# A product per head from exponentials scaled in place, and 20 gate and up units between the score matmuls

### Which function is being tuned?

```python
xn = _layernorm(x, axis=-1)
w = (xn @ W.T).reshape(Bb, Tt, HEAD, DIM_HEAD).transpose(0, 2, 1, 3)   # 16 heads of 128
q, k, v = _rms_norm(w, g1), _rms_norm(w, g2), _rms_norm(w, g3)
att = jnp.einsum('bhid,bhjd->bhij', q, k) / sqrt_d
score = jax.nn.softmax(att, axis=-1) + jax.nn.softmax(att, axis=-2)
s = jnp.einsum('bhij,bhjd->bihd', score, v).reshape(Bb, Tt, C) @ W
fuse = silu((xn @ w_gate) * s_gate) * ((xn @ w_up) * s_up)
x = x + s * silu((fuse @ w_down) * s_down)
```

### What was edited?

Each row of E is scaled in place, E * (f_bc + rS), and one set of 32 matmuls makes the result. Rows 0 to 10 of head h - 1 are scaled and multiplied in head h, rows 11 to 15 in head h + 1. In the room of the other 32 matmuls, one gate and up unit runs in each of heads 1 to 15 (EARLY is 20); five more run behind the last head. An early unit's silu is made from an Exp on ScalarE and four operations on VectorE. The sums-only exponentials go back into their PSUM bank. The main loop of gate and up starts at unit 20, and its outputs, weights and the weights ws lie elsewhere in SBUF. The order in which ws and wgu are loaded follows that. The core of the diff:

```diff
+        LATE_ROWS = 5
+        EARLY = 20
+        LATE_Y = (0,) * 5 + (2,) * 5 + (0,) * 14
+        MAIN_Y = (0,) * 14 + (3, 3, 3, 1, 1, 1, 1, 3, 3, 3)
+        FILL = (3,) * 5 + (1,) * 5 + (3,) * 4 + (0,) * 10
...
             def y_matmul(h, m):
-                row, n = divmod(m % 32, 2)
+                row, n = divmod(m, 2)
+                if n == 0:
+                    t.wait_ge(sem["z_set"], 16 * h + row + 1)
...
+            def early_matmul(u, m):
+                blk, half = divmod(u, 2)
+                up, k = divmod(m, 16)
+                pofs = early_bank(u) + 512 * up
+                if m == 0:
+                    t.wait_ge(wgu_ld[wgu_place(blk)], 16 * wgu_loads(blk))
+                    if u <= 15:
+                        t.wait_ge(sem["cs_copied"], u + 1)
+                    if u >= 1:
+                        t.wait_ge(sem["early_clamped"], u if u <= 15 else u - 2)
+                elif m == 16 and u >= 1:
+                    t.wait_ge(sem["early_fused"], u if u <= 15 else u - 2)
...
                     if h >= 1:
-                        for m in range(y_before(s), y_before(s + 1)):
+                        for m in range(fill, fill + FILL[s]):
+                            early_matmul(h - 1, m)
+                        fill += FILL[s]
+                    if h >= 2:
+                        for m in range(late, late + LATE_Y[s]):
+                            y_matmul(h - 2, m)
+                        late += LATE_Y[s]
+                    if h >= 1:
+                        for m in range(main, main + MAIN_Y[s]):
                             y_matmul(h - 1, m)
-            for m in range(64):
+                        main += MAIN_Y[s]
+            t.wait_ge(sem["exp_done"], SLOTS * NH)
+            for m in range(32):
+                early_matmul(15, m)
+            for m in range(2 * (16 - LATE_ROWS), 32):
+                y_matmul(NH - 2, m)
+            for u in (16, 17):
+                for m in range(32):
+                    early_matmul(u, m)
+            for u in (18, 19):
+                for m in range(8 * (u - 18), 8 * (u - 17)):
+                    y_matmul(NH - 1, m)
+                for m in range(32):
+                    early_matmul(u, m)
+            for m in range(16, 32):
                 y_matmul(NH - 1, m)
...
+            def scale_row(h, row):
+                if row == 0:
+                    v.wait_ge(sem["f_in"], 16 * (h + 1))
+                    v.wait_ge(sem["rs_set"], h + 1)
+                rb = row_block(row)
                 v.scalar_tensor_tensor(
+                    E[:, e_slot(h, row), :], f_bc[h % 2][:, :], rS[h % 2][:, rb:rb + 1],
+                    E[:, e_slot(h, row), :], ALU.add, ALU.mult).then_inc(sem["z_set"], 1)
+            def result(h):
+                v.wait_ge(sem["y_done"], h + 1)
+                v.tensor_scalar_mul(rn[:, h, 0:1024], PS[:, 3072:4096],
+                                    gv[:, 3:4]).then_inc(sem["y_set"], 1)
+            def early_clamp(u):
...
+                v.tensor_scalar(early_g[:, :], PS[:, pofs:pofs + 512], sgv[:, blk:blk + 1], -80.0,
+                                ALU.mult, ALU.max).then_inc(sem["early_clamped"], 1)
+            def early_gate(u):
+                v.wait_ge(sem["early_exp"], u + 1)
+                v.tensor_scalar_add(early_e[:, :], early_e[:, :], 1.0).then_inc(sem["early_inv"], 1)
+                v.wait_ge(sem["early_inv"], 2 * u + 1)
+                v.reciprocal(early_e[:, :], early_e[:, :]).then_inc(sem["early_inv"], 1)
+                v.wait_ge(sem["early_inv"], 2 * u + 2)
+                v.tensor_mul(early_g[:, :], early_g[:, :],
+                             early_e[:, :]).then_inc(sem["early_gated"], 1)
+            def early_product(u):
...
+                v.scalar_tensor_tensor(
+                    fuse_at(blk)[:, 512 * half:512 * (half + 1)], PS[:, pofs:pofs + 512],
+                    suv[:, blk:blk + 1], early_g[:, :],
+                    ALU.mult, ALU.mult).then_inc(sem["early_fused"], 1)
...
+            for h in range(NH):
                 if h >= 1:
+                    row_sums(h - 1)
+                if h >= 2:
+                    for row in range(16 - LATE_ROWS, 16):
+                        scale_row(h - 2, row)
+                if h >= 1:
+                    early_clamp(h - 1)
+                    scale_row(h - 1, 0)
+                    scale_row(h - 1, 1)
+                    early_gate(h - 1)
+                if h >= 2:
+                    result(h - 2)
+                if h >= 1:
+                    scale_row(h - 1, 2)
+                    scale_row(h - 1, 3)
+                    early_product(h - 1)
+                    for row in range(4, 7):
+                        scale_row(h - 1, row)
                 if h + 1 < NH:
...
                     turned_and_scaled(h + 1)
                 if h >= 1:
-                    column_part(h - 1)
+                    for row in range(7, 10):
+                        scale_row(h - 1, row)
+                v.wait_ge(sem["cs_done"], h + 1)
+                v.tensor_copy(S2[h % 2][:, 0:8], PS[:, 2048:2056]).then_inc(sem["cs_copied"], 1)
+                if h >= 1:
+                    scale_row(h - 1, 10)
...
                     if first:
-                        dst, total = escr[:, :], S2[h % 2][:, rb:rb + 1]
+                        dst, total = scores, S2[h % 2][:, rb:rb + 1]
...
+                    if h >= 1 and sl == 8:
+                        early_exp(h - 1)
+            for u in range(15, EARLY):
+                early_exp(u)
...
-                y.dma_start(out=bass.AP(f_dram, 1024 * (h - 1), [[8, 128], [1, 8]]),
-                                in_=rS[:, 0:8]).then_inc(sem["f_out"], 16)
+                    y.dma_start(out=bass.AP(f_dram, 1024 * (h - 1), [[1, 128], [128, 8]]),
+                                in_=rS[(h - 1) % 2][:, 0:8],
+                                allow_slow_non_contiguous=True).then_inc(sem["f_out"], 16)
                     y.wait_ge(sem["f_out"], 16 * h)
...
+                    y.wait_ge(sem["f_in"], 16 * h)
                 if h + 1 < NH:
...
                     turn(h + 1)
```

More of the change, by code:

```diff
@@ L28 @@
     "rnT_in0", "rnT_in1", "rnTq_set", "att_done", "exp_done",
-    "cs_done", "cs_copied", "s_all", "rs_set", "f_out", "f_in", "vv1_set",
-    "y1_done", "y1s_set", "y2_done", "y_set",
+    "cs_done", "cs_copied", "s_all", "rs_set", "f_out", "f_in", "z_set", "y_done", "y_set",
+    "early_gate", "early_up", "early_clamped", "early_exp", "early_inv", "early_gated", "early_fused",
     "s_done", "s_staged", "s_out0", "s_out1",
@@ L64, in build @@
     E = sb("E", [128, 24, 1024], BF16, 96 * KB)
[L65 to L68, removed]
+    fuse_a = sb("fuse_a", [128, 4, 1024], BF16, 192 * KB)
+    fuse_b = sb("fuse_b", [128, 2, 1024], BF16, 203 * KB)
+    fuse_c = sb("fuse_c", [128, 2, 1024], BF16, 156 * KB)
+    fuse_d = sb("fuse_d", [128, 56, 1024], BF16, 32 * KB)
+    wgu = [sb(f"wgu{i}", [128, 2, 16, 128], BF16, 160 * KB + i * 8 * KB) for i in range(4)]
+    wdb = [sb(f"wdb{i}", [128, 4, 512], BF16, 160 * KB + i * 4 * KB) for i in range(8)]
+    silu_t = [sb(f"silu_t{i}", [128, 512], F32, 144 * KB + 2 * KB * i) for i in range(2)]
     sd_bc = sb("sd_bc", [128, 2048], F32, 0)
@@ L80, in build @@
     rnTq = [sb(f"rnTq{i}", [128, 16, 128], BF16, 168 * KB + i * 4 * KB) for i in range(2)]
[L81 to L84, removed]
+    f_bc = [sb(f"f_bc{i}", [128, 1024], F32, 144 * KB + i * 4 * KB) for i in range(2)]
+    early_e = sb("early_e", [128, 512], F32, 152 * KB)
+    early_g = sb("early_g", [128, 512], F32, 154 * KB)
     ws = [sb(f"ws{i}", [128, 2048], BF16, o * KB) for i, o in enumerate(
-        (176, 180, 184, 188, 192, 196, 203, 160, 164))]
+        (160, 164, 168, 172, 128, 132, 136, 140, 104))]
     w_sq = [sb(f"w_sq{i}", [128, 512], F32, 203 * KB + i * 2 * KB) for i in range(2)]
@@ L96, in build @@
     Sc = sb("Sc", [128, 16], F32, sml + 448)
-    rS = sb("rS", [128, 16], F32, sml + 512)
+    rS = [sb(f"rS{i}", [128, 16], F32, sml + o) for i, o in enumerate((512, 2880))]
     shift = sb("shift", [128, 2], F32, sml + 576)
@@ L158, in e_slot, with wgu_place, wgu_loads, fuse_at @@
             return (16 * h + row) % 24
-        def y_before(s):
-            return 3 * s - 2 * min(max(s - 17, 0), 4)
+        LATE_ROWS = 5
[3 more added lines that the diff above has]
+        FILL = (3,) * 5 + (1,) * 5 + (3,) * 4 + (0,) * 10
+        def wgu_place(blk):
+            return 2 + blk % 2 if blk < 10 else (blk - 8) % 4
+        def wgu_loads(blk):
+            return sum(wgu_place(b) == wgu_place(blk) for b in range(blk + 1))
+        def fuse_at(blk):
+            if blk < 4:
+                return fuse_a[:, blk, :]
+            if blk < 6:
+                return fuse_b[:, blk - 4, :]
+            if blk < 8:
+                return fuse_c[:, blk - 6, :]
+            return fuse_d[:, (1, 3, 0, 2)[blk - 8] if blk < 12 else blk - 8, :]
+        def early_bank(u):
```

(199 more changed lines are left out.)

21 lines of the change are left out of this document (4 added, 17 removed).

### Where does the old version spend its time?

One profiled execution on the slowest core, in us unless ns is written; L12 is line 12 of the kernel. 1 busy time (PEld: TensorE's weight loads), 2 busy tenths in 40 slices (PEclk: granted clock), 3 DMA queues, 4 the chain that ended last, 5 costly groups with the idle time before them and its releaser, 6 DMA issues.

```text
span 2176.5 us, 27191 instructions; the slowest of 8 cores (2170.4 to 2176.5 us)
## 1 busy us (share of the span) xinstructions
PE 2114.1 (97%) x10752; PEld 947.8 (44%) x10752; DVE 421.3 (19%) x576; ACT 672.8 (31%) x1250; POOL 92.1 (4%) x175
## 2 busy tenths in 40 slices
PE   4999989999999999999999999999999999999998
PEld 2444424444444444444444444444444444444443
DVE  3545422222222211111111111111101002020202
ACT  4455569999999200111110011111110000000000
POOL 1000000000000000000000000000000000000000
PEclk9999979999999999999999999999999999999999
DMA  9721013333432102222222222222222325353532
GB/s 175 158 72 65 1 30 50 63 63 63 66 69 50 49 39 107 78 78 78 78 78 78 78 78 77 74 71 72 76 78 78 122 91 150 102 142 101 139 113 68
DMA packets 87948, 179.27 MB, mean 82 GB/s; under 512 B 41360, under 2 KB 53904, under 8 KB 77456
## 3 DMA queue, kind: packets, MB, share of 16 engines
q0 software_dynamic: 31360, 117.45, 19.3%
q1 hardware_dynamic: 55312, 59.85, 10.6%
q10 hardware_dynamic: 1152, 0.23, 0.2%
HBM read 122.91 MB, written 12.65 MB: 62 GB/s over the span
## 4 chain that ended last, share of the span: by engine, by line
PE 76%; ACT 18%; DMA 4%; issue 2%; DVE 0%; ACTq 0%; POOL 0%; SPq 0%; DVEq 0%; POOLq 0%
PE PS L298 20%; PE PS L294 20%; PE PS L314 15%; ACT E L570 12%; PE PS L201 8%; ACT escr L570 6%; PE PS L328 5%; PE PS L276 5%; DMA whT<-wt_in 3%; PE PS L244 1%; DMA x_t<-x_in 0%; PE PS L182 0%; PE PS L220 0%; PE PS L226 0%; ACT xnT_t L540 0%
## 5 line engine op out<-in xcount | busy, mean ns | idle before, releaser
L298 PE MATMUL PS<-xnT_lo,wgu 128*128 128x512 bf16 x2048 | 462.9, 379 | 0.0
L294 PE MATMUL PS<-xnT_lo,wgu 128*128 128x512 bf16 x2048 | 462.9, 379 | 0.0
L314 PE MATMUL PS<-wdb,fuse 128*128 128x512 bf16 x1536 | 332.2, 379 | 0.0
L580 ACT ACTIVATE silu_t<-PS,sgv 128x512 f32<-128x512 f32 x128 | 88.1, 688 | 788.5 <-PE PS L298 788.5
L298 PEld LDWEIGHTS PS<-xnT_lo,wgu 128*128 128x128 bf16 x2048 | 200.4, 98 | 241.6
L294 PEld LDWEIGHTS PS<-xnT_lo,wgu 128*128 128x128 bf16 x2048 | 200.4, 98 | 241.6
L570 ACT ACTIVATE E<-PS,shift 128x1024 bf16<-128x1024 f32 x256 | 298.6, 1237 | 3.8 <-PE PS L244 3.4
L460 DVE SCALAR_TENSOR_TENSOR fuse<-PS,suv,silu_t 128x512 bf16<-128x512 f32 x128 | 96.1, 751 | 787.2 <-ACT silu_t L580 787.2
L244 PE MATMUL PS<-rnT,rnTq 128*128 128x512 bf16 x768 | 237.6, 392 | 7.7 <-ACT E L570 3.9
L314 PEld LDWEIGHTS PS<-wdb,fuse 128*128 128x128 bf16 x1536 | 150.2, 98 | 181.3
L570 ACT ACTIVATE escr<-PS,shift 128x1024 bf16<-128x1024 f32 x128 | 157.8, 1233 | 0.0
(11 more groups left out here) (58 smaller groups left out, 1028.6 us busy)
## 6 DMA issues: line engine op xcount, KB each, us to landing
wgu<-wgu_in POOLq DMA_DIRECT2D x64, 1024.0 KB, 5.0
wdb<-wd_in POOLq DMA_DIRECT2D x64, 512.0 KB, 3.5
x_t<-x_in SPq DMA_DIRECT2D x16, 1024.0 KB, 5.5
whT<-wt_in POOLq DMA_DIRECT2D x8, 1024.0 KB, 23.3
f_bc<-f_dram SPq DMA_DIRECT2D x16, 512.0 KB, 7.2
xr_t<-x_in SPq DMA_DIRECT2D x32, 256.0 KB, 7.3
out<-outs_t SPq DMA_DIRECT2D x32, 256.0 KB, 6.3
ws<-ws_in POOLq DMA_DIRECT2D x18, 256.0 KB, 6.4
```

The costliest lines, as they stand in the source:

```text
L294: t.matmul(PS[:, pg:pg + 512], w[:, 0, k, :], xnT_lo[:, k, 512 * half:512 * (half + 1)], start=(k == 0), stop=(k == 15))
L298: mm = t.matmul(PS[:, pg + 512:pg + 1024], w[:, 1, k, :], xnT_lo[:, k, 512 * half:512 * (half + 1)], start=(k == 0), stop=(k == 15))
L314: mm = t.matmul(PS[:, 512 * rt:512 * (rt + 1)], fuse[:, 4 * q + u, 128 * rt:128 * (rt + 1)], wdb[grp % 8][:, u, :], start=(q == 0 and u == ...
L580: s.activation(silu_t[u % 2][:, :], PS[:, pg:pg + 512], AF.Silu, bias=0.0, scale=sgv[:, blk:blk + 1]).then_inc(sem["silu_set"], 1)
```

### What were the times without the change?

| what | value |
|---|---|
| time, median of 3 runs | 2178.97 us (2178.01 to 2179.07) |
| the profiled execution: its time, its span | 2178.22 us, 2176.5 us |
| PE, ACT, DVE busy | 2114.1 us (97%), 672.8 us (31%), 421.3 us (19%) |
| chain that ended last: PE, ACT | 76%, 18% (E and escr of L570) |
| 560 to 740 us: PE, ACT, DVE busy | 179.05, 159.56, 47.91 us of 180 |
| rnTq (128x2048) on DVE, mean | 753 ns |
| last exponential begins, projection's first matmul | 718.23 us, 733.53 us |

### Faster or slower?

New time over old: 1.1187, so slower.

The changed kernel took 2439.76 us (median) beside 2178.55 us for the kernel before on the same chip: a ratio of 1.1187, 95% interval 1.1159 to 1.1214. The profiled execution has a span of 2437.3 us and took 2438.94 us. One of its four runs and some runs of the experiments took longer at a lower clock on the cores of one die or of both (2780.63 us here); the ratios leave these out, and the medians given, taken over all runs, lie within 0.9 us of the medians without them.

The account below looks back on a forecast made before the run. It took TensorE to bound the main loop and VectorE to be tighter in the heads and bound their end. Main loop -144.6, longer heads +31 and their end +38 gave -76 us, so 2103 us, 8 times in 10 between 2070 and 2142.

Parts of the forecast that it names:

- The units that leave the main loop: Gate and up main loop, bounded by TensorE: twenty units of 32 matmuls at 0.226 us leave it, saving 144.6 us.
- The row scaling: VectorE in each head: sixteen row scalings and one result at 1.28 us each, 21.8 us together.
- The way to end slower that was named: Heads: a row scaling takes 2.07 us, a head about 37 us, the kernel about 2245 us; slower had chance 0.06.
- The path from the sums to f_bc: Each head: row 0 waits for sums, write and a landing of 7.2 us, some 9 to 10 us.
- if the write of single elements is slow, near 2140: Write of the reciprocals to DRAM: if slow, the kernel takes near 2140 us instead of 2103.
- the five late rows and the clamp: VectorE work in front of row 0 of a head while f_bc is on its way: 7.1 us.
- The five operations of an early unit: VectorE in each head: at most 0.75 us each, say 3.5 us together.
- The length of a head: ScalarE 26.9 us, VectorE 26.7 us; with the wait for f_bc 28.4 us a head, instead of 26.3.
- The end of the heads: After the last head, VectorE bounds: about 52 us against 14.5 us for 64 matmuls before, costing 38 us.
- The sum: Whole kernel: -144.6 + 31 + 38 = -76 us, so 2103 us; 0.92 chance of faster by over 0.2%.
- the 31 us put down for longer heads: Heads: at 28.4 us a head, 15 x 2.1 = 31 us lost.

### Why was the prediction wrong?

**Main cause.** The kernel became 261 us slower because the change writes a head's 1,024 column reciprocals to DRAM as single elements of 4 bytes, instead of 128 runs of 32 bytes, and the head waits until that write is complete: 16.9 us in the mean instead of 2.2. With the write alone put back to runs of 32 bytes the changed kernel took 2143.15 us instead of 2439.76, and with the write of single elements alone put into the old kernel that kernel took 2428.93 us instead of 2178.6. In the first of these two the factors of the columns land in another order: no kernel with a quick write and the right order was measured.

**The units that leave the main loop: right.** Twenty units fewer were forecast to save 144.6 us; the main loop's gate and up matmuls fell from 925.8 to 781.2 us, 144.6 us.

**The row scaling: right.** Priced at 1.28 us, measured 1.274 us. The way to end slower that was named, a scaling of 2.07 us, did not happen (its head was put at 37 us; the prediction's own terms, 16 x 2.07 + 1.28 + 3.5 + 1.4, make 39.3). The kernel ended slower by another way.

**The path from the sums to f_bc: this step failed.** The prediction allowed "some 9 to 10 us" for the sums, the write and the landing of f_bc, 7.2 us of them for the landing, so 2 to 3 us were left for the sums and the write. That is the price of a write in 32-byte runs, which took 2.2 us in the kernel before. The write of single elements took 16.9 us in the mean, and in the head at 702 us the path from the sums to the first row scaling took 25.2 us (702.22 to 727.44). The single elements were seen: "if the write of single elements is slow, near 2140". What failed is the size given to that, 37 us over 15 heads, about 2.5 us each; no row before showed a write of such a pattern. The product of every head stands behind this write, so what it takes beyond the five late rows and the clamp, which VectorE works off meanwhile, is paid in every head. The wait also holds the result of the head before last: that result needs nothing of the transfer, but in VectorE's program it stands behind rows 0 and 1 and the early unit's gate, and it began at 734.43, after them. In that head TensorE then stood 16.0 us before the products of slot 14. Moving the result ahead of row 0 was not tried.

**The five operations of an early unit: undersized.** The operations on VectorE that make an early unit's silu were put at 3.5 us together, at most 0.75 us each. The reciprocal of 128 x 512 takes 3.35 us by itself; the five sum to 0.75 + 0.42 + 3.35 + 0.69 + 0.75 = 5.96 us. This was the second error: with the write in runs, replacing the reciprocal by an operation of 0.43 us, which leaves the gate's division out, took the kernel from 2143.15 to 2092.2 us and a head from 29.85 to 26.99 us. The Trainium skill, "VectorE: DVE Perf Modes", section "First, the fixed hardware budget", says that a reciprocal runs an iterative division with a repeat count of 8. The trace shows no repeat count, but it agrees in that the operation costs a multiple, 6.0 times by the element: from 16 elements (0.253 us) to 512 (3.353 us) it grows by 6.25 ns an element, and two operations of the kernel before that scale and multiply by 1.04 ns (0.751 us for 512, 1.284 us for 1,024). The reciprocals by shape in the changed kernel:

```profile
L502 DVE RECIPROCAL early_e<-early_e 128x512 f32<-128x512 f32 x20 | 67.1, 3353 | 2.1
...
L471 DVE RECIPROCAL rS<-Sc 128x16 f32<-128x16 f32 x16 | 4.0, 253 | 1.7
```

**The length of a head: the bounds held, the wait did not.** ScalarE's bound was put at 26.9 us and VectorE's at 26.7, and a wait for f_bc was to make 28.4 of it. VectorE was called the tighter engine, which these two figures do not say. With the write in runs and the reciprocal replaced, a head was 26.99 us, with ScalarE busy 26.91 of 26.96: its bound was right. With the write alone put back it was 29.85 us. There the wait for f_bc was gone: VectorE stood 0.0 us before the row scalings, since the write (1.6 us) and the landing (3.9 us, where 7.2 had been put) ended within the late rows and the clamp. The length came from VectorE's 27.2 us of work and its two waits for ScalarE, and 2.86 us of it went with the reciprocal. The lines of the kernel with the write in runs:

```profile
L479 DVE SCALAR_TENSOR_TENSOR E<-f_bc,rS,E 128x1024 bf16<-128x1024 f32 x256 | 312.3, 1273 | 0.0
...
f_bc<-f_dram SPq DMA_DIRECT2D x16, 512.0 KB, 3.9
```

**The end of the heads: right but for the same two errors.** It was put at 52 us. The changed kernel took 92.6 us from the last write to the projection, 37 us of them for the write alone; with the write in runs it was 62.8 us, and with the reciprocal replaced as well 53.8 us.

**The sum.** The forecast was 2103 us between 2070 and 2142. With the write in runs the kernel took 2143.15 us, and with the reciprocal replaced as well 2092.2 us. That these lie so near the forecast is in part luck. Of the 31 us put down for longer heads, mostly for the wait for f_bc, only 9.6 were paid with both repaired (15 x 0.64); with the write in runs alone the reciprocal cost 51 us that were not put down. One access pattern on the path that sets each head outweighed the whole balance by 297 us (2439.76 less 2143.15).

### What carries over to other kernels?

A small transfer on a path that every iteration waits for is priced by its pattern, not by its bytes: 4 KB took 1.6 to 2.2 us as 128 runs of 32 bytes and 17 to 21 us as 1,024 single elements, each in the mean of a kernel; single transfers of the latter took from 8 to 37 us. When a change moves a permutation from an engine's operand into a DMA's access pattern, ask what the innermost run becomes, and measure that transfer first. Price every operation by its own kind: a reciprocal of 128 x 512 took 3.35 us and an addition of the same shape 0.42. And look for work that is ready but queued behind an operation that waits for a transfer, as the result was here; no run shows what moving it would give back.

### What did the runs show of the hardware?

**The write is complete long after its packets.** The write was issued at 702.83 and the read that waits for it at 722.79. The DMA view of the changed kernel from 702.0 to 706.2 us, then that from 706.0 to 722.7 us:

```profile
DMA packets 1041, 0.01 MB, mean 3 GB/s; under 512 B 1040, under 2 KB 1040, under 8 KB 1040
...
q1 hardware_dynamic: 1040, 0.00, 11.1%
```

```profile
DMA packets 1, 0.02 MB, mean 1 GB/s; under 512 B 0, under 2 KB 0, under 8 KB 0
```

All 1,040 small packets of the queue (1,024 elements and 16 more) were over before 706.2, and the trace has none of this queue in flight for 16 us after; yet the completion came at 722.7. So the wait is not in the recorded packets of this core's DMA engines, and their busy share for this queue (2.2% from 702 to 723 us) shows nothing of it. Why the completion is late stays open. Two candidates that no run took apart: the eight cores write at the same time, and neighbouring elements in memory come from different partitions. The Trainium skill, "DMA: Bandwidth & Descriptors", section "Rules for kernel authors", says that a strided last dimension becomes one descriptor per element and should be rearranged; the trace agrees by its packets, with 69,648 of that queue instead of 55,312, which is 16 x 896 more. The Trainium skill, "DMA: Bandwidth & Descriptors", section "Anatomy of one DMA — SWDGE (gpsimd) path", on transfers that GpSimd issues, puts most of a fixed cost of about 2 us on the receipt of the write from the target memory. This write is issued by SyncE's queue. Its 1.6 us in runs lies near that figure; for single elements the wait behind the last packet is 16 us, and there the measurement decides.

**The clock after a stall.** The windows view of the changed kernel, from the stretch in which TensorE stood (window, its length, then busy time in us of TensorE, its weight loads, VectorE, ScalarE and GpSimd, granted clock, DMA share, GB/s):

```profile
722.79:735.80 13.01, 0.00 (x0) 0.00 (x0) 8.15 (x7) 0.00 (x0) 0.00 (x0) 0.51 0.37 81
735.80:741.00 5.20, 5.14 (x15) 1.91 (x16) 5.20 (x5) 1.87 (x3) 1.05 (x2) 0.59 0.58 65
741.00:750.00 9.00, 8.96 (x99) 4.72 (x98) 7.37 (x11) 9.00 (x17) 0.00 (x0) 1.00 0.12 23
```

TensorE made no matmul for 16 us up to 735.86; the granted clock was 0.51 in the last 13 us of that and 0.59 in the next 5.2 us, mostly the lower of its two levels (1.2 of 2.4 GHz), and then full. In those 5.2 us it made 15 matmuls, which at the 0.226 us of the main loop are 3.4 us: this stall cost some 2 us more than its length. Over the whole span TensorE was busy 2054.5 us, and 2018.9 us for as many matmuls in the same kernel with the write in runs: 35.6 us more, about 2.2 us a head. The latter's page:

```profile
PE 2018.9 (94%) x10240; PEld 906.3 (42%) x10240; DVE 755.0 (35%) x880; ACT 675.1 (32%) x1250; POOL 92.2 (4%) x175
...
PEclk9999979999999998999999999999999999999999
```
